# Two edge stages on one core: gathers first, scatter-adds last in GpSimd's pass

## The edit

In both edge stages POOL's list is put in another order. In layer 0 the gathers of pair p + 4 (and the few late gathers of node values) now stand ahead of the scatter-adds of pair p - 1 in a pass. In layer 1 the power for pair p + 4 stands first, then the gathers of pair p + 5, then the scatter-adds of pair p - 1. Leads, buffers, waits and all other engines' lists are as before.

```diff
-        passes(pool, PAIRS, [(-1, scatter), (4, gather(0)), (4, gather(1)), (4, late)])
+        passes(pool, PAIRS, [(4, gather(0)), (4, gather(1)), (4, late), (-1, scatter)])
...
-        passes(pool, PAIRS, [(-1, scatter), (5, gather(0)), (5, gather(1)), (4, root)])
+        passes(pool, PAIRS, [(4, root), (5, gather(0)), (5, gather(1)), (-1, scatter)])
```

## The computation

```python
def layer(x, a, src, dst, edge4, edge_scalars):
    f = linear(x) * a                        # 160 -> 160, scalars and vectors
    w = network(edge_scalars)                # per edge
    g = f[src]                               # gather, 25,000 rows
    mid = products(w, g, edge4)              # per edge
    agg = segment_sum(mid, dst, 100000)      # scatter-add
    return self_connection(x) * a + out(agg) # layer 0: out times alpha(agg); layer 1: silu and gates

x = layernorm(x + layer0(x, node_vec1, src, dst, edge_attr_4, edge_attr_8))
x = layernorm(x + layer1(x, node_vec1, src, dst, edge_attr_4, edge_attr_64))
```

## Baseline

| | |
|---|---|
| median of 3 runs | 2877.31 us (2870.36 to 2890.04) |
| the profiled execution | 2874.62 us, span 2872.9 us |
| POOL busy | 2378.9 us, 83% |
| PE busy | 2398.8 us, 83% |
| DVE busy | 2289.0 us, 80% |
| chain that ended last | DVE 46%, issue 9%, PE 5%, POOL 3%, DMA 2% |
| granted TensorE clock, mean | 0.985 |

### Its profile

How to read it: one execution, slowest core, us unless ns; L and a number is a source line. 1 busy time by engine, 2 the same in 40 slices (tenths; PEclk the granted TensorE clock), 3 DMA queues, 4 the chain that set the end, 5 groups by cost and what they waited for, 6 DMA issues and landing times.

```text
span 2872.9 us, 68676 instructions
## 1 busy us (share of the span) xinstructions
PE 2398.8 (83%) x14998; PEld 2020.5 (70%) x14998; DVE 2289.0 (80%) x9604; ACT 1777.2 (62%) x4904; POOL 2378.9 (83%) x2228
## 2 busy tenths in 40 slices
PE   2323887888885788888888789999999999999997
PEld 1113776777774576777777678888888888888886
DVE  7992455455553899999999779999999999999998
ACT  1211444444443344444444469999999999999998
POOL 6777787788885688888888689999999999999997
PEclk9999999999997899999999999999999999999999
DMA  5894887788886455555555456666666666666664
GB/s 204 351 328 93 192 201 185 189 199 203 199 199 147 79 85 84 84 83 84 85 84 84 84 183 227 224 230 226 224 224 228 227 224 225 227 226 225 225 226 169
DMA packets 401150, 521.97 MB, mean 182 GB/s; under 512 B 174666, under 2 KB 256848, under 8 KB 401104
## 3 DMA queue, kind: packets, MB, share of 16 engines
q1 hardware_dynamic: 292816, 452.80, 46.7%
q0 software_dynamic: 81536, 67.80, 17.6%
q10 hardware_dynamic: 26752, 0.86, 0.6%
HBM read 263.43 MB, written 257.40 MB: 181 GB/s over the span
## 4 chain that ended last, share of the span: by engine, by line
DVE 46%; issue 9%; PE 5%; POOL 3%; DMA 2%; DVEq 1%; ACT 1%; POOLq 0%; ACTq 0%
DVE n_stats L1460 13%; DVE n_y L1480 6%; DVE n_z L1500 6%; DVE n_mv L1465 4%; DVE pair L1491 4%; DVE pair L1488 2%; POOL d_agg L946 2%; DVE g_y L1108 2%; DVE g_x L1134 2%; DMA g_agg<-d_agg,g_idx 2%; DVE g_stats L1113 1%; PE pair L1026 1%; POOL g_agg L925 1%; DVE g_msg L1184 1%; DVE g_qy L1180 1%
## 5 line engine op out<-in xcount | busy, mean ns | idle before, releaser
L1372 PE MATMUL pair<-n1w,n_x1T 128*128 128x192 f32 (+2 forms) x2352 | 406.2, 322 | 0.0
L1432 ACT ACTIVATE n_x<-n_y,n_shift,n_rstd 128x160 f32<-128x160 f32 x784 | 344.2, 509 | 94.9 <-POOL n_shift L1320 94.7
L946 POOL DMA_INDIRECT d_agg<-g_total,g_rows x196 | 317.2, 1618 | 87.9 <-issue 70.4
L597 POOL DMA_INDIRECT d_agg<-total,rows x196 | 313.4, 1599 | 86.6 <-issue 50.3
L1372 PE MATMUL pair<-n0w,n_xT 128*128 128x160 f32 (+3 forms) x2352 | 365.8, 305 | 14.2 <-DVE n_y L1480 12.6
L1372 PEld LDWEIGHTS pair<-n1w,n_x1T 128*128 128x128 f32 x2352 | 348.8, 191 | 21.4
L1372 PEld LDWEIGHTS pair<-n0w,n_xT 128*128 128x128 f32 x2352 | 338.9, 191 | 25.1 <-issue 12.8
L1318 POOL TENSOR_TENSOR n_rstd<-n_var,n_half 128x8 f32<-128x8 f32 (+1 forms) x199 | 324.1, 1628 | 26.3 <-DVE n_var L1471 20.7
L1441 ACT ACTIVATE n_res<-n_z,n_shift,n_rstd 128x160 f32<-128x160 f32 x784 | 343.8, 511 | 2.7 <-POOL n_shift L1320 2.7
L1333 POOL TENSOR_TENSOR n_b<-n_b,n_x 128x640 f32<-128x640 f32 x196 | 304.0, 1551 | 15.4
L1397 PE MATMUL pair<-n_s,ident 128*128 128x384 f32 x784 | 285.4, 486 | 0.0
(11 more groups left out here) (195 smaller groups left out, 6559.4 us busy)
## 6 DMA issues: line engine op xcount, KB each, us to landing
d_agg<-zero SPq DMA_DIRECT2D x196, 384.0 KB
n_s<-d_agg SPq DMA_DIRECT2D x196, 384.0 KB, 4.1
d_agg<-zero SPq DMA_DIRECT2D x98, 644.0 KB
n_s<-d_agg SPq DMA_DIRECT2D x196, 322.0 KB, 3.5
n_x<-in_x SPq DMA_DIRECT2D x196, 320.0 KB, 3.0
out<-n_res SPq DMA_DIRECT2D x196, 320.0 KB, 2.2
d_ybase<-yb SPq DMA_DIRECT2D x98, 160.0 KB
g_yb<-d_ybase SPq DMA_DIRECT2D x98, 160.0 KB, 2.2
```

Source lines behind the costliest of these rows:

```text
L597: pool.indirect_dma_start(t["agg0"], at, total[:, q.h, j, :], None, compute_op=ALU.add).then_inc(s[f"sc{q.h}"], 16)
L946: pool.indirect_dma_start(t["agg1"], at, total[:, q.h, j, :], None, compute_op=ALU.add).then_inc(s[f"sc{q.h}"], 16)
L1372: return pe.matmul(o[:, d, c0:c0 + width], xTs[:, chunk * P:chunk * P + P], w[:, at:at + width], start=start, stop=stop, skip_group_check= ...
L1432: ins = act.activation(x1[:, q.h3, j, :], y[:, q.h, j, :], ACT.Identity, bias=shift[:, q.h, J + j:J + j + 1], scale=rstd[:, q.h, J + j:J + ...
```

## Forecast, written ahead of the run

The prediction took GpSimd (POOL) to set the pace in layer 0 and VectorE (DVE) in layer 1, with GpSimd just as full. Its terms, 31 + 6 + 2 - 6 = +33 us, gave 2910 us, 8 times in 10 between 2876 and 2938.

## Measured

The kernel now needs 2.3% more time.

| | before | after |
|---|---|---|
| median | 2880.15 us (4 runs, 2870.36 to 2890.04) | 2945.89 us (4 runs, 2942.32 to 2948.5) |
| span of the profiled execution | 2872.9 us | 2946.8 us |

The ratio is 1.0228, 95% interval 1.0198 to 1.0257: the change made the kernel slower by some 66 us. First the head of the page after: span, busy time by engine, and the chain that ended last.

A forecast was written before the change was run, and what follows sets the result against it.

The forecast's parts named there:

- 31 + 6 us: Layer 1: 31 us from VectorE stalling in every second pair, 6 us for one more pair of scatter-adds at the end.
- the starts and the slack: Layer 0's end and the starts cost 2 us, less 6 us for what slack absorbs and layer 0 may give.
- a loop from a variance over GpSimd back to VectorE: Layer 1: variance, power, gathers and landing need 5.6 us against 4.97 available; some 0.65 us stall, 48 times, 31 us.
- The end of layer 1: After layer 1's last gather comes one more pair of scatter-adds, costing about 6 us.
- layer 0 would neither lose nor gain: Layer 0 keeps its cyclic order and GpSimd's pace of 6.6 us a pair: between -10 and +5 us, about 0.
- The other side: Layer 1's stall is absorbed, layer 0 loses 21 us of waits: near 2850 us; faster by over 1% had chance 0.09.

## Review

### Why the prediction was half right

The prediction forecast a loss of 33 us, and 66 us came, in two losses of about equal size. It found that of layer 1: its terms for that stage, 31 + 6 us, stand against 38 us in the profiles. It missed that of layer 0: its terms for that stage, the starts and the slack, +2 - 6 us, stand against 33. The causes are a wait of VectorE for gathers that now stand behind the power (30.6 us in layer 1) and a store of zeros whose packets now run ahead of a scatter-add's (a pair of layer 0 takes 6.91 us on the mean in place of 6.59).

**The cause in layer 1, as forecast: a loop from a variance over GpSimd back to VectorE.** The prediction said that VectorE, which it took to work there without a gap at some 7.05 us a pair (it was busy 552.0 of the 600 us from 1000 to 1600), would stall some 0.65 us in every second pair, 31 us in all. The cause: the power (1.04 us) now stands ahead of the next gathers and needs the variance that VectorE makes shortly before, and VectorE wants those gathers 4.97 us after the variance. The changed kernel shows that path in 5.59 us, 0.62 more than there was, and VectorE waits 30.6 us for gathers, in 49 waits. The two signals in the path, for which the prediction had no row and took 0.2 and 0.15 us, were 0.08 and 0.21. With only the power put ahead of the gathers, and the scatter-adds left first, the kernel took 2915.8 us against 2879.3, and VectorE waited 27.9 us in 49 waits; with the scatter-adds last but the power behind the gathers it took 2878.2 us, and only one such wait was left. So the power's place alone makes most of the loss, 28 of 38 us by the profiles of layer 1, and the scatter-adds' place alone makes none; some 10 us come only with both.

**The end of layer 1, about right as a term, but not a loss by itself.** The prediction put 6 us for one more pair of scatter-adds after the last gather. From the last gather to the last scatter-add it took 46.0 us after and 39.5 before: 6.5 us. But with the scatter-adds last and the power in its old place, that stretch was 5.3 us longer and the kernel no slower, as its pairs ran at 7.03 in place of 7.08 us. In the changed kernel nothing pays for the end: its pairs are 7.41 us apart, against 7.37 with only the power moved, and this and the longer end are the 10 us that need both moves.

**The step that failed: layer 0 would neither lose nor gain.** The prediction said that the cyclic order of gathers and scatter-adds is as before, with the gathers one pair further ahead, and that GpSimd's pace would stay, between -10 and +5 us. The cyclic order is as before, but layer 0 lost 33 us; with layer 0's order alone the kernel took 2908.1 us against 2879.3. What was left out is what the gathers set going when they come a pair earlier. SyncE stores zeros in layer 1's table, and sends one of the two stores of a pair when that pair's output products are done. This store now goes out some 2.2 to 2.5 us behind the start of a pair of scatter-adds, where it was 3.5 us in the quick part of layer 0 before:

```profile
699.41 1.62 POOL L597 DMA_INDIRECT d_agg<-total,rows  x1 [0.30 <-issue]
...
702.88 3.44 SPq L558 DMA_DIRECT2D d_agg<-zero  x2
...
705.90 1.62 POOL L597 DMA_INDIRECT d_agg<-total,rows  x1 [0.37 <-ACT total L744]
```

Those are the kernel before at 700 us, where pairs of scatter-adds start 6.4 to 6.5 us apart (the x2 row starts with this store); the changed kernel at 502 us:

```profile
501.95 1.61 POOL L597 DMA_INDIRECT d_agg<-total,rows  x1 [0.83 <-DMA d_agg<-total,rows]
...
504.30 4.72 SPq L558 DMA_DIRECT2D d_agg<-zero  x2
...
508.80 1.62 POOL L597 DMA_INDIRECT d_agg<-total,rows  x1 [0.75 <-issue]
```

The DMA packets in the traces show what that does. Counted from the start of a pair's first scatter-add, in medians, the packets of this store ran at 5.36 us in the quick pairs of the kernel before, behind those of the second scatter-add at 4.67. In the changed kernel the store's packets run at 4.03 us and the second scatter-add's only then, at 5.16; without any zeros they came at 4.59. So the pair lands later: 6.0 us after its first start in the changed kernel, 5.4 without the zeros. The next scatter-adds wait for that landing, and start 0.84 us behind it in the changed kernel; the two gathers, some 2.6 us with their gaps, no longer cover it. So a pair takes 6.91 us on the mean in place of 6.59, as the kernel before ran most but not all of its pairs at 6.4: from the first pair to the last that is 31 of the 33 us.

Two runs show that the store's place is the cause. With that one store held back by about 1.1 us, and the rest of layer 0 in the new order, the kernel took 2881.2 us, level with before (ratio 1.0006, 0.9985 to 1.0027), and the packets were back in the places of the old quick pairs, the store's at 5.36 us, the second scatter-add's at 4.67. With all zeros stored first, the pairs ran at 6.42 us, none of 80 above 6.7, though ScalarE still waited 123 us for landings in 500 us; so it isn't the closer tie to the landings that costs.

The Trainium skill, on the page "DMA: Bandwidth & Descriptors", section "Issuing engines are not separate DMA queues", says that transfers started by different engines run on the same 16 DMA engines and interleave. The runs agree: SyncE's stores and GpSimd's scatter-adds are issued by different engines, and with the store held back the second scatter-add's packets came at 4.67 us in place of 5.15.

**The trace had warned.** The kernel before ran pairs 22 to 38 of layer 0 at 6.85 to 7.2 us and most others at 6.4. The prediction read 6.6 us from the mean over 300 to 900 us as one pace with idle time almost all of issue (102.4 of 126.2 us by its rows), where it is two: the slow one is what the new order holds for the whole stage. In those slow pairs the store's packets already ran ahead of the second scatter-add's, at 4.42 against 5.21 us. Had the timeline been read at 500 us and at 700 us, the two positions of the store of zeros would have been seen.

**The other side.** The prediction's strongest way to a faster kernel, a stall absorbed and 21 us of waits gone from layer 0, did not come: the path from the variance was as long as taken (5.59 us against 5.6), with a landing of 2.70 us against 2.60, and the idle time before layer 0's scatter-adds grew from 0.78 to 1.14 us a pair.

What stays open is why the store comes earlier in the new order. TensorE no longer waits for gathers (100.8 us from 300 to 900 us before), and that this wait had held the store back is a reading that no run tried. The slow pairs of the kernel before speak against it as the whole reason: TensorE waited there 23.0 us in 15 waits (430 to 540 us), longer each time than in the quick ones (47.1 us in 45, from 560 to 850), and the store was early all the same. Nor does the store's place decide every pair: with it held back, 21 of 80 pairs were still above 6.7 us, with the store's packets at the same 5.36 us. The other store of a pair was not moved by itself; the first scatter-add's packets, which come next after it, lie at 2.7 to 2.9 us with and without zeros.

### What to carry to other kernels

An engine that works a list in a loop has no first and last: putting an entry from the front to the back only shifts the others by one pass, so ask what runs a pass earlier, and what that sets going. Work that comes earlier can send its bulk stores ahead of small transfers on the path: look where such stores start against the transfers whose landing is waited for, and look at the distances of pairs one by one, as a mean can hide two paces. And a small step moved ahead of a gather ties the gather to what the step needs: add up that path, from the producer over the step and the landing to the consumer, against the time that the consumer leaves.

### What was not expected of the hardware

A stage ran at two paces with the same program. In the quick pairs of the kernel before, the packets of the store of zeros came behind those of a pair's second scatter-add (5.36 and 4.67 us after the pair's start), in the slow ones ahead of them (4.42 and 5.21). With the old order, 19, 24 and 47 of 80 pairs of layer 0 ran above 6.7 us in three profiles, and the kernel's times lay between 2865.93 and 2899.22 us in 19 runs; with the store of zeros moved, ten runs lay between 2878.86 and 2883.69. A scatter-add of 128 rows landed 3.5 us after its start (median) without the zeros, and 3.9 with the new order of layer 0 and the zeros beside it; the pairs were 6.42 and 6.91 us apart.
